# A graph network's last two layers: skip product, bias and edge term move from the finish to the pass and to TensorE

## The chip, the cores and the metric

The kernel runs on one core of a Trainium2 chip. The time is device microseconds of one execution, the median of several runs.

## The reference, cut to what matters

Four residual stages on 3,125 nodes with 128 features and 53,125 edges. The last stage is two transformer convolutions in a row, with four heads of 32 features; the change acts on these.

```python
def conv(x, edge_weight, Wq, bq, Wk, bk, Wv, bv, We, Ws, bs):
    q = (x @ Wq + bq).reshape(n, 4, 32)            # k, v in the same way
    e = (edge_weight[:, None] @ We).reshape(-1, 4, 32)
    alpha = einsum('ehc,ehc->eh', q[dst], k[src] + e) / sqrt(32)
    p = exp(alpha - segment_max(alpha, dst)[dst])
    w = p / segment_sum(p, dst)[dst]
    out = segment_sum((v[src] + e) * w[..., None], dst)
    return out + x @ Ws + bs

h = conv(relu_of_layernorm(x), ...1)     # first of the last two layers
x = x + conv(h, ...2)                    # second
```

## The kernel before

Nodes lie in 25 blocks of 128, edges in tiles of 128, four tiles to a group, 104 groups to a pass. In an attention pass GpSimd issues one indirect gather a tile of key and value rows into a ring of 15 groups; TensorE spreads the query rows to the edges and sums messages by node, transposed, in `numS`. Eight more rows a node, in `extS`, hold for each head the sum of p and the sum of p times the edge weight. After a pass comes the finish: a block of `numS` is turned back, divided by the sum of p, and the skip product and the edge part (edge weight sum times `We`, plus bias, plus x in the last layer) are added. In the first of the two layers the finished rows are turned and made into the key and value table of the next pass, then into its query table; in the second they are stored. GpSimd makes the edge parts after its last gather of the pass.

Of the kernel before, what the change touches and what calls it, by code (L numbers as in the profile page):

```python
# [31 lines left out]
def gnn_stack_kernel(nc, A, out):  # L32
# [11 lines left out]
    N, D = A["x"].shape  # L44
    E = A["src"].shape[0]
    P = 128
# [7 lines left out]
    NBK = -(-N // P)  # L54
    NV = NBK * P
# [27 lines left out]
    with ctx:  # L83
        ctx.enter_context(nc.allow_non_contiguous_dma(reason="columns of a few vectors, and one value for each window"))

        def sb(name, shape, dt=f32):
            return ctx.enter_context(nc.sbuf_tensor(name, shape, dt))
# [4 lines left out]
        def dram(name, shape, dt=f32):  # L92
# [85 lines left out]
        WeH8 = [sb(f"edge_weight_by_head_{i}", [P, 8]) for i in range(2)]  # L178
        WeB = [sb(f"edge_weight_row_{i}", [P, D]) for i in range(2)]
        wecol = sb("edge_weight_columns", [P, 4])  # L180
# [19 lines left out]
        Sl = stage.rearrange("p (g t j) -> p g t j", t=TPG, j=P)  # L200
        edge_part = ring[:, at_part:at_part + NV].rearrange("p (b d) -> p b d", d=D)
        squares = ring[:, at_part:at_part + N]
# [21 lines left out]
        tmpA = msg[:, 1, :, :]  # L224
        tmpB = msg[:, 0, :, :]
        basisW = prod[:, 1, :].rearrange("p (b d) -> p b d", d=D)
# [26 lines left out]

        names = """query_pads_stored tstored0 tstored1 tstored2 tstored3 tstored4 staged_odd part_ready ext_zeroed edge_ready
            spans_ready offsets_ready offsets_read consts_ready edges_zeroed edges_loaded dst_copied pads_stored dst_loaded x_zeroed x_loaded
# [18 lines left out]
        NDL = 16 * (3 * HEADS + 3)  # L274
        NWEIGHTS = 6 + 2 * 11 + 4 + 6
        SBASE = [0, 4 * NG, 5 * NG, NG, 2 * NG, 3 * NG]
# [217 lines left out]
        def _(pool):  # L494
# [58 lines left out]

            def edge_parts(j):

                pool.wait_ge(S["part_ready"], j + 1)
                for b0, b1 in ((0, 1), (1, 3), (3, 6), (6, 10), (10, 15), (15, 20), (20, NBK)):
                    m = b1 - b0
                    part = edge_part[:, b0:b1, :]
                    own.step(pool.tensor_tensor(  # L560
                        part.rearrange("p b (h d) -> p b h d", h=HEADS),
                        WeB[j][:].rearrange("p (h d) -> p h d", h=HEADS).unsqueeze(1).broadcast_to([P, m, HEADS, HD]),
                        exN2[:, b0:b1, 0:4].unsqueeze(3).broadcast_to([P, m, HEADS, HD]), ALU.mult))
                    pool.wait_ge(own.sem, own.value())
                    last = pool.tensor_tensor(part, part, brow[:, 1 + j, :].unsqueeze(1).broadcast_to([P, m, D]), ALU.add)
                    if j == 1:
                        own.step(last)
                        pool.wait_ge(own.sem, own.value())
                        last = pool.tensor_tensor(part, part, xN[:, b0:b1, :], ALU.add)
                    last.then_inc(S["edge_ready"], m)  # L570

            pool.wait_ge(S["idx_ready"], 1)
# [10 lines left out]
            attention_gathers(KV[0], ATT[1])  # L583
            edge_parts(0)
            pool.wait_ge(S["ext_psum"], 2)
            pool.memset(extS[:, 0:NV], 0.0).then_inc(S["ext_zeroed"], 1)
            pool.wait_ge(S["fin_psum"], 4 * NBK)
            pool.memset(numS[:, 0:NV], 0.0).then_inc(S["zeroed"], 1)
            attention_gathers(KV[1], ATT[2])
            edge_parts(1)  # L590


        @block.scalar
        def _(act):
# [14 lines left out]
            for q in range(2):  # L609
                for m, x in enumerate("kvq"):  # L610
                    load(Rq[q][:, m * D:(m + 1) * D], A[f"L3_gnn_W{x}{q + 1}"])
                    load(bq[q][:, m * D:(m + 1) * D], A[f"L3_gnn_b{x}{q + 1}"].unsqueeze(0).broadcast_to([P, D]))
                load(Wsk[q][:], A[f"L3_gnn_Ws{q + 1}"])
                load(wecol[:, q:q + 1], A[f"L3_gnn_We{q + 1}"].rearrange("a d -> d a"))
                load(wecol[:, 2 + q:3 + q], A[f"L3_gnn_bq{q + 1}"].unsqueeze(1))
                load(brow[:, 1 + q, :], A[f"L3_gnn_bs{q + 1}"].unsqueeze(0).broadcast_to([P, D]))
                load(WeB[q][:], A[f"L3_gnn_We{q + 1}"].broadcast_to([P, D]))
            load(basisW, A["L1_gnn_weight"].rearrange("b i o -> i b o"))
# [19 lines left out]
            for q in range(2):  # L638
                act.mul(Rq[q][:, 2 * D:3 * D], Rq[q][:, 2 * D:3 * D], SC)
                act.mul(Rq[q][:, 3 * D:3 * D + 4], QXf[0][:, 512 + 4 * q:516 + 4 * q], SC)  # L640
                act.mul(bq[q][:, 2 * D:3 * D], bq[q][:, 2 * D:3 * D], SC)
                act.mul(bq[q][:, 3 * D:3 * D + 4], QXf[0][:, 520 + 4 * q:524 + 4 * q], SC)
            act.copy(facs[:], neg_iota_p[:].broadcast_to([P, 2])).then_inc(S["wprep_done"], 1)

# [175 lines left out]
            for b in range(NBK):  # L820
                turned(b, 4)
            attention(ATT[2])


        @block.vector
        def _(dve):
# [494 lines left out]
            query_tables(0)  # L1321

            def scaled_rows(b, j):

                dve.wait_ge(S["fin_psum"], (3 + j) * NBK + b + 1)
                if b == 0 or b in (1, 3, 6, 10, 15, 20):
                    dve.wait_ge(S["edge_ready"], j * NBK + next(e for e in (1, 3, 6, 10, 15, 20, NBK) if e > b))
                rden = exN2[:, b, 4:8].unsqueeze(2).broadcast_to([P, HEADS, HD])
                tt(tmpA[:, b % 4, :].rearrange("p (h d) -> p h d", h=HEADS),
                   NU[b % 2][:, 0:P].rearrange("p (h d) -> p h d", h=HEADS), rden, ALU.mult)  # L1330
                tt(tmpB[:, b % 4, :], QXf[b % 2][:, 512:512 + D], edge_part[:, b, :], ALU.add).then_inc(S["fin_used"], 1)

            def summed_rows(b, j):

                dve.wait_ge(S["fin_used"], (3 + j) * NBK + b + 1)
                if j == 0:
                    if b >= 2:
                        dve.wait_ge(S["hT_psum"], 4 * NBK + b - 1)
                    tt(hrow[:, b % 2, :], tmpA[:, b % 4, :], tmpB[:, b % 4, :], ALU.add).then_inc(S["h_row"], 1)
                else:  # L1340
                    tt(xN[:, b, :], tmpA[:, b % 4, :], tmpB[:, b % 4, :], ALU.add).then_inc(S["xo_ready"], 1)

            for j in range(2):
                attention(ATT[1 + j])
                dve.memset(done_mark[:], 0.0).then_inc(S["numT_ready"], 1)
                extras()
                then(dve.tensor_scalar(exN2[:, 0:NBK, 0:4], exN[:, 0:NBK, 0:4], 1e-30, None, ALU.max))
                then(dve.reciprocal(exN2[:, 0:NBK, 4:8], exN2[:, 0:NBK, 0:4]))
                tt(exN2[:, 0:NBK, 0:4], exN[:, 0:NBK, 4:8], exN2[:, 0:NBK, 4:8], ALU.mult).then_inc(S["part_ready"], 1)
                for i in range(NBK + 5):  # L1350
                    if i < NBK:
                        scaled_rows(i, j)
                    if 0 <= i - 1 < NBK:
                        summed_rows(i - 1, j)
                    if j == 0 and 0 <= i - 4 < NBK:
                        stage_table(i - 4, KV[1])
                if j == 0:
                    query_tables(1)
# [3 lines left out]
        def _(pe):  # L1362
# [23 lines left out]
            for q in range(2):  # L1386
                mm(QXf[0][:, 512 + 4 * q:516 + 4 * q], wqT[:, q, :], WeH8[q][:, 4:8])
                last = mm(QXf[0][:, 520 + 4 * q:524 + 4 * q], hrow[:, q, :], WeH8[q][:, 4:8])
            last.then_inc(S["wmul_ready"], 1)
# [35 lines left out]
            def finish_block(b, f):  # L1425
# [10 lines left out]
                if f == 1:  # L1436
                    mm(o, numT[:, w], I[:], stop=False)
                    last = mm(o, hT[:, w], rootW[:], start=False)
                else:
                    last = pe.transpose(o, hT[:, w] if f == 2 else numT[:, w], I[:])  # L1440
                    if f > 2:
                        last = mm(QXf[b % 2][:, 512:512 + D], hT[:, w], Wsk[f - 3][:])
                last.then_inc(S["fin_psum"], 1)

            def norm_tables(f, m, n):
# [17 lines left out]
            def attention(a):  # L1463
# [46 lines left out]
                def node_sums(s):  # L1510

                    c, g = divmod(s, GPC)
                    off = offsets(s, f"off_{k}")
                    pe.wait_ge(S["s_ready"], sb0 + s + 1)
                    pe.wait_ge(S["msg_ready"], b + s + 1)
# [118 lines left out]
            for b in range(NBK):  # L1634
                table_block(b, 3, QUERY[0])
            attention(ATT[1])
            transposes_of_extras(1)
# [7 lines left out]
            for b in range(NBK):  # L1645
                table_block(b, 4, QUERY[1])
            attention(ATT[2])
            transposes_of_extras(2)
# [21 lines left out]
```

## Time and profile before

| | |
|---|---|
| time, median of 3 runs | 3536.64 us (3533.01 to 3540.58) |
| profiled execution: its own time, and its span | 3523.76 us, 3522.0 us |
| busy: PE, DVE, ACT, POOL | 2563.5, 2068.8, 1556.1, 2363.2 us |
| chain that ended last, by engine | POOL 40%, PE 29%, issue 16%, DVE 8% |
| gathers of key and value rows | 832, busy 815.6 us, idle before them 294.4 us |
| first of the two passes, from its first gather's landing to the last | about 2288 to 2829 us |
| its finish, to the next pass's first gather | 2866 to 2909 us |
| second finish, to the end | 3484 to 3522 us |

PE is TensorE, DVE VectorE, ACT ScalarE, POOL GpSimd. A chain is followed back from the last instruction to what released each step; "issue" is time in which the engine waited for nothing that the profile shows.

### The profile page before, as it was taken

To read this page: it belongs to the slowest core of one execution; us is meant where nothing else is said; L and a number is where in the kernel's file an instruction comes from. 1 tells how busy PE (TensorE), PEld (TensorE's weight loads), DVE (VectorE), ACT (ScalarE), POOL (GpSimd) and SP (SyncE) were. 2 spreads that over 40 slices of the span, in tenths; PEclk is the share of its full clock that TensorE was granted. 3 is DMA by queue.
4 is the path that set the end of the run, shared out by engine and by line. 5 is a ranking of instruction groups with operands and counts; after the bars stand their busy time and mean duration, and the time that the engine had idled before them with its cause. 6 is when DMAs were issued, how large, how long until landed. Compare 5 with 4: busy or idle time off the path is not lost.

```text
span 3522.0 us, 52138 instructions
## 1 busy us (share of the span) xinstructions
PE 2563.5 (73%) x15364; PEld 1971.8 (56%) x15364; DVE 2068.8 (59%) x4219; ACT 1556.1 (44%) x3919; POOL 2363.2 (67%) x2449
## 2 busy tenths in 40 slices
PE   3498898864444468888678888567777785777777
PEld 3476676443444446666555565356666664666665
DVE  5265555633332257777567777447777674677777
ACT  2466665510000054444254444346666534666662
POOL 1777777067777737777667777277777727777773
PEclk9988777955555579999879999769999887898997
DMA  5533433222112122222132222176666617666661
GB/s 105 91 84 83 83 81 66 108 88 53 52 52 53 52 69 62 62 63 59 44 90 62 63 62 56 56 210 185 179 182 181 173 44 212 177 182 185 177 179 31
DMA packets 351654, 360.72 MB, mean 102 GB/s; under 512 B 125198, under 2 KB 274389, under 8 KB 351381
## 3 DMA queue, kind: packets, MB, share of 16 engines
q0 software_dynamic: 89600, 211.77, 22.8%
q1 hardware_dynamic: 255638, 143.69, 15.7%
q10 hardware_dynamic: 6148, 1.93, 0.3%
q8 instruction: 139, 2.28, 0.3%
q14 instruction: 129, 1.06, 0.1%
HBM read 327.08 MB, written 30.26 MB: 101 GB/s over the span
## 4 chain that ended last, share of the span: by engine, by line
POOL 40%; PE 29%; issue 16%; DVE 8%; DMA 4%; ACT 2%; SPq 1%; ACTq 1%; DVEq 0%; POOLq 0%
POOL gathered_rows L532 25%; PE QX L1366 17%; POOL gathered_rows L549 15%; PE NU L1366 7%; PE MTB L1366 3%; DMA gathered_rows<-key_value_rows,src_index 2%; DVE gathered_rows L834 1%; ACT normed_block L656 1%; DVE sums_transposed L834 1%; DVE messages L834 1%; PE MID L1366 1%; ACTq L601 1%; DMA gathered_rows<-gcn_rows 1%; DMA open_tiles<-end_ahead_penalty 0%; PE MTB L1399 0%
## 5 line engine op out<-in xcount | busy, mean ns | idle before, releaser
L532 POOL DMA_INDIRECT gathered_rows<-key_value_rows,src_index x832 | 815.6, 980 | 294.4 <-issue 251.8
L549 POOL DMA_INDIRECT gathered_rows<-gcn_rows,src_index x720 | 684.1, 950 | 301.2 <-issue 213.6
L834 DVE TENSOR_TENSOR sums_transposed<-sums_transposed,NU 128x512 f32 x624 | 425.2, 681 | 709.3 <-PE NU L1366 707.3
L1366 PE MATMUL NU<-gathered_rows 128*128 128x128 f32 x2496 | 493.2, 336 | 348.0 <-DMA gathered_rows<-relation_rows,src_relation_index 272.3
L1366 PEld LDWEIGHTS NU<-gathered_rows 128*128 128x128 f32 x2496 | 451.0, 242 | 400.0 <-issue 334.6
L532 POOL DMA_INDIRECT gathered_rows<-gat_rows,src_index x416 | 404.9, 973 | 195.0 <-issue 123.4
L549 POOL DMA_INDIRECT gathered_rows<-relation_rows,src_relation_index x416 | 398.6, 958 | 142.8 <-issue 126.5
L794 ACT ACTIVATE gathered_rows<-iota_window,dst_in_window_by_edge 128x128 f32<-128x128 f32 x832 | 264.8, 389 | 439.9 <-PE NU L1366 436.2
L1366 PE MATMUL NU<-edge_node_onehot,messages 128*128 128x128 f32 x2496 | 452.4, 311 | 9.2 <-DVE messages L834 8.7
L1366 PE MATMUL MTB<-edge_node_onehot,edge_factors 128*8 128x128 f32 (+1 forms) x2496 | 416.8, 294 | 6.1 <-DVE extra_sums_transposed L834 6.0
L1366 PEld LDWEIGHTS NU<-edge_node_onehot,messages 128*128 128x128 f32 x2496 | 407.2, 222 | 24.2 <-issue 15.7
L729 ACT ACTIVATE edge_node_onehot<-iota_window,dst_in_window_by_edge 128x128 f32<-128x128 f32 x1248 | 394.7, 386 | 34.4 <-PE MTB L1366 32.8
L1366 PE MATMUL QX<-query_window,node_edge_onehot 128*128 128x132 f32 (+1 forms) x1248 | 202.5, 303 | 120.5 <-DMA query_window<-query_rows 46.7
L834 DVE TENSOR_TENSOR query_key_products<-QX,gathered_rows 128x512 f32<-128x512 f32 x208 | 142.4, 684 | 250.9 <-DMA gathered_rows<-key_value_rows,src_index 195.7
L1366 PE MATMUL QX<-query_window,gathered_rows 128*128 128x384 bf16 x1120 | 217.6, 345 | 93.2 <-DVE gathered_rows L834 93.2
L1366 PEld LDWEIGHTS MTB<-edge_node_onehot,edge_factors 128*8 128x8 f32 (+1 forms) x2496 | 213.0, 96 | 127.8 <-issue 25.6
L698 ACT ACTIVATE window_distance<-dst_in_window_row,minus_partition 128x512 bf16<-128x512 bf16 x312 | 224.2, 719 | 123.7 <-DMA dst_in_window_row<-dst_in_window 86.5
L1366 PEld LDWEIGHTS QX<-query_window,node_edge_onehot 128*128 128x128 f32 x1248 | 178.0, 219 | 149.1 <-issue 121.0
L834 DVE TENSOR_TENSOR extra_sums_transposed<-extra_sums_transposed,MTB 8x512 f32 (+1 forms) x312 | 209.7, 672 | 83.5 <-PE MTB L1366 81.3
L649 ACT ACTIVATE inverse_deviation<-window_distance,epsilon 128x5 f32<-128x5 f32 (+2 forms) x24 | 7.1, 297 | 551.1 <-DVE window_distance L880 551.1
L1366 PE MATMUL NU<-start_penalty,zero_weights 128*128 128x384 bf16 x624 | 240.1, 385 | 0.0
L709 ACT COPY query_edge_term<-QX 128x16 f32<-128x16 f32 x208 | 38.7, 186 | 390.5 <-DVE query_key_products L834 387.7
(294 smaller groups left out, 4206.4 us busy)
## 6 DMA issues: line engine op xcount, KB each, us to landing
query_window<-query_rows SPq DMA_DIRECT2D x832, 66.0 KB
dst_in_window_row<-dst_in_window SPq DMA_DIRECT2D x156, 256.0 KB
gathered_rows<-key_value_rows,src_index POOLq DMA_INDIRECT x832
relation_rows<-gathered_rows SPq DMA_DIRECT2D x25, 512.0 KB, 2.6
gathered_rows<-gcn_rows,src_index POOLq DMA_INDIRECT x720, 2.5
dst_in_window_row<-src_place_and_block SPq DMA_DIRECT2D x28, 256.0 KB, 4.8
gathered_rows<-gat_rows,src_index POOLq DMA_INDIRECT x416
query_window<-gat_target_scores SPq DMA_DIRECT2D x416, 2.0 KB
```

The lines of the kernel that those rows point to most:

```text
L532: pool.indirect_dma_start(out=rows_of(a, s)[:, t, :], out_offset=None, in_=a["table"], in_offset=bass.IndirectOffsetOnAxis(ap=srcI[:, TPG ...
L549: pool.indirect_dma_start(out=linear_rows(p["k"], k)[:, t, :], out_offset=None, in_=p["table"], in_offset=bass.IndirectOffsetOnAxis(ap=p[" ...
L601: act.dma_start(dst, src).then_inc(S["weights_in1"], 16)
L649: act.activation(rstd[:, s:e], mv[:, s:e, 1], ACT.Sqrt, bias=eps_t[:]).then_inc(S["sqrt_done"], 1)
L656: act.activation(hrow[:, b % 2, :], xN[:, b, :], ACT.Relu, bias=nbias[:, b:b + 1], scale=rstd[:, b:b + 1]).then_inc(S["h_row"], 1)
L698: own.step(act.activation(STa[:, s % 2, :], drow_sb[:, half, q:q + TPG * P], ACT.Square, bias=neg_iota_p[:]))
L709: act.copy(qwe[:, s // GPC % 2, :, TPG * g:TPG * (g + 1)].rearrange("p h t -> p t h"), QX[s % 2][:, :, D:D + HEADS]).then_inc(S["qwe_kept" ...
L729: last = act.activation(to[:, t, :], iota_j[:], ACT.Square, bias=dstP[:, TPG * s + t:TPG * s + t + 1], scale=-1.0)
L794: last = act.activation(to[:, t, :], iota_j[:], ACT.Square, bias=dstP[:, TPG * k + t:TPG * k + t + 1], scale=-1.0)
L834: return dve.tensor_tensor(o, x, y, op)
L1366: return pe.matmul(o, l, r, start=start, stop=stop)
```

## The change

GpSimd no longer makes edge parts. At the head of each of the last two passes TensorE makes the skip product and adds the bias by a second product with a row of ones; VectorE writes the result over `hT` (first layer) or adds it to `xN` (second). In the finish a block of `numS` is multiplied by the identity, and the edge weight sums of the block by `We` laid out by head (8 rows) are added in the same accumulation; VectorE divides once and adds once. The clearing of `extS` before the last pass goes from GpSimd to ScalarE.

```diff
-        WeB = [sb(f"edge_weight_row_{i}", [P, D]) for i in range(2)]
+        WeR = [sb(f"edge_weight_rows_by_head_{i}", [8, D]) for i in range(2)]
...
@@ gpsimd
-            def edge_parts(j):
-                pool.wait_ge(S["part_ready"], j + 1)
-                for b0, b1 in ((0, 1), (1, 3), (3, 6), (6, 10), (10, 15), (15, 20), (20, NBK)):
...
             attention_gathers(KV[0], ATT[1])
-            edge_parts(0)
-            pool.wait_ge(S["ext_psum"], 2)
-            pool.memset(extS[:, 0:NV], 0.0).then_inc(S["ext_zeroed"], 1)
             pool.wait_ge(S["fin_psum"], 4 * NBK)
             pool.memset(numS[:, 0:NV], 0.0).then_inc(S["zeroed"], 1)
             attention_gathers(KV[1], ATT[2])
-            edge_parts(1)
@@ scalar
+                act.copy(WeR[q][:], QXf[1][0:8, D * q:D * (q + 1)])
...
             for b in range(NBK):
                 turned(b, 4)
+            act.wait_ge(S["fin_psum"], 4 * NBK)
+            act.copy(extS[:, 0:NV], zeros_w[0:8, 0:1].broadcast_to([8, NV])).then_inc(S["ext_zeroed"], 1)
             attention(ATT[2])
@@ vector
+            def skip_rows(j):
+                for q in range(NCHK):
+                    dve.wait_ge(S["skip_psum"], NCHK * j + q + 1)
+                    w = slice(*CH[q])
+                    part = NU[q % 2][:, 0:CH[q][1] - CH[q][0]]
+                    if j == 0:
+                        dve.tensor_copy(hT[:, w], part).then_inc(S["skip_used"], 1)
+                    else:
+                        tt(xN_flat[:, w], part, xN_flat[:, w], ALU.add).then_inc(S["skip_used"], 1)
+                dve.wait_ge(S["skip_used"], NCHK * (j + 1))
...
             def scaled_rows(b, j):
                 dve.wait_ge(S["fin_psum"], (3 + j) * NBK + b + 1)
-                if b == 0 or b in (1, 3, 6, 10, 15, 20):
-                    dve.wait_ge(S["edge_ready"], j * NBK + next(e for e in (1, 3, 6, 10, 15, 20, NBK) if e > b))
                 rden = exN2[:, b, 4:8].unsqueeze(2).broadcast_to([P, HEADS, HD])
                 tt(tmpA[:, b % 4, :].rearrange("p (h d) -> p h d", h=HEADS),
-                   NU[b % 2][:, 0:P].rearrange("p (h d) -> p h d", h=HEADS), rden, ALU.mult)
-                tt(tmpB[:, b % 4, :], QXf[b % 2][:, 512:512 + D], edge_part[:, b, :], ALU.add).then_inc(S["fin_used"], 1)
+                   NU[b % 2][:, 0:P].rearrange("p (h d) -> p h d", h=HEADS), rden, ALU.mult).then_inc(S["fin_used"], 1)
 
             def summed_rows(b, j):
...
-                    tt(hrow[:, b % 2, :], tmpA[:, b % 4, :], tmpB[:, b % 4, :], ALU.add).then_inc(S["h_row"], 1)
+                    tt(hrow[:, b % 2, :], tmpA[:, b % 4, :], hT[:, b * P:(b + 1) * P], ALU.add).then_inc(S["h_row"], 1)
                 else:
-                    tt(xN[:, b, :], tmpA[:, b % 4, :], tmpB[:, b % 4, :], ALU.add).then_inc(S["xo_ready"], 1)
+                    tt(xN[:, b, :], tmpA[:, b % 4, :], xN[:, b, :], ALU.add).then_inc(S["xo_ready"], 1)
 
             for j in range(2):
+                skip_rows(j)
                 attention(ATT[1 + j])
...
                 then(dve.reciprocal(exN2[:, 0:NBK, 4:8], exN2[:, 0:NBK, 0:4]))
-                tt(exN2[:, 0:NBK, 0:4], exN[:, 0:NBK, 4:8], exN2[:, 0:NBK, 4:8], ALU.mult).then_inc(S["part_ready"], 1)
@@ tensor
+                pe.transpose(QXf[1][0:8, D * q:D * (q + 1)], WeH8[q][:], I[:])
...
+                elif f > 2:
+                    mm(o, numT[:, w], I[:], stop=False)
+                    last = mm(o, extT[:, w], WeR[f - 3][:], start=False)
                 else:
                     last = pe.transpose(o, hT[:, w] if f == 2 else numT[:, w], I[:])
-                    if f > 2:
-                        last = mm(QXf[b % 2][:, 512:512 + D], hT[:, w], Wsk[f - 3][:])
                 last.then_inc(S["fin_psum"], 1)
+
+            def skip_rows(j):
+                pe.wait_ge(S["fin_used"], (3 + j) * NBK)
+                for q in range(NCHK):
+                    if q >= 2:
+                        pe.wait_ge(S["skip_used"], NCHK * j + q - 1)
+                    m = (CH[q][1] - CH[q][0]) // P
+                    for i in range(m):
+                        o = NU[q % 2][:, i * P:(i + 1) * P]
+                        mm(o, hT[:, CH[q][0] + i * P:CH[q][0] + (i + 1) * P], Wsk[j][:], stop=False)
+                        last = mm(o, ones_row[:], brow[0:1, 1 + j, :], start=False)
+                    last.then_inc(S["skip_psum"], 1)
...
+                    if L3 and s < 2:
+                        pe.wait_ge(S["skip_used"], NCHK * k)
...
+            skip_rows(0)
             attention(ATT[1])
...
+            skip_rows(1)
             attention(ATT[2])
```

## Rows read from the trace of the kernel before

**Rows 1.** Windows: length, busy PE, PEld, DVE, ACT, POOL (instructions), clock, DMA.

```profile
2871.20:2886.90 15.70, 12.31 (x57) 9.63 (x58) 13.22 (x42) 2.39 (x9) 14.84 (x13) 0.80 0.14 51
2886.90:2904.50 17.60, 16.36 (x86) 12.03 (x85) 14.68 (x57) 3.98 (x15) 4.52 (x2) 1.00 0.32 112
2904.50:2930.00 25.50, 9.74 (x54) 7.02 (x52) 7.50 (x28) 4.03 (x8) 16.12 (x17) 0.84 0.70 192
3489.10:3511.70 22.60, 13.36 (x45) 9.12 (x45) 19.74 (x44) 0.00 (x0) 21.25 (x18) 0.50 0.12 35
```

**Rows 2.** Timeline of the last finish: start, duration, engine, line, operation, idle before.

```profile
3489.11 0.29 DVE L834 TENSOR_TENSOR messages<-NU,window_distance 128x128 f32<-128x128 f32 x1 [1.65 <-POOL gathered_rows L569]
...
3505.91 1.35 DVE L834 TENSOR_TENSOR x_rows<-messages 128x128 f32<-128x128 f32 x1
...
3512.15 0.28 DVE L834 TENSOR_TENSOR x_rows<-messages 128x128 f32<-128x128 f32 x1
...
3512.55 0.63 PE L1366 MATMUL QX<-skip_weight,h_transposed 128*128 128x128 f32 x2
```

More of the change, by code:

```diff
@@ L200, in gnn_stack_kernel @@
         Sl = stage.rearrange("p (g t j) -> p g t j", t=TPG, j=P)
-        edge_part = ring[:, at_part:at_part + NV].rearrange("p (b d) -> p b d", d=D)
         squares = ring[:, at_part:at_part + N]
@@ L224, in gnn_stack_kernel @@
         tmpA = msg[:, 1, :, :]
-        tmpB = msg[:, 0, :, :]
+        xN_flat = xN[:].rearrange("p b d -> p (b d)")
         basisW = prod[:, 1, :].rearrange("p (b d) -> p b d", d=D)
@@ L251, in gnn_stack_kernel @@
         QXf = [q[:].rearrange("p t w -> p (t w)") for q in QX]
-        names = """query_pads_stored tstored0 tstored1 tstored2 tstored3 tstored4 staged_odd part_ready ext_zeroed edge_ready
+        names = """query_pads_stored tstored0 tstored1 tstored2 tstored3 tstored4 staged_odd ext_zeroed skip_psum skip_used
             spans_ready offsets_ready offsets_read consts_ready edges_zeroed edges_loaded dst_copied pads_stored dst_loaded x_zeroed x_loaded
@@ L274, in gnn_stack_kernel @@
         NDL = 16 * (3 * HEADS + 3)
-        NWEIGHTS = 6 + 2 * 11 + 4 + 6
+        NWEIGHTS = 6 + 2 * 10 + 4 + 6
         SBASE = [0, 4 * NG, 5 * NG, NG, 2 * NG, 3 * NG]
@@ L552, in linear_gathers @@
                         ).then_inc(lgathered[q % LRING], 16)
-            def edge_parts(j):
-                pool.wait_ge(S["part_ready"], j + 1)
-                for b0, b1 in ((0, 1), (1, 3), (3, 6), (6, 10), (10, 15), (15, 20), (20, NBK)):
[L558 to L570, printed above, removed]
             pool.wait_ge(S["idx_ready"], 1)
@@ L616, in _ @@
                 load(brow[:, 1 + q, :], A[f"L3_gnn_bs{q + 1}"].unsqueeze(0).broadcast_to([P, D]))
-                load(WeB[q][:], A[f"L3_gnn_We{q + 1}"].broadcast_to([P, D]))
             load(basisW, A["L1_gnn_weight"].rearrange("b i o -> i b o"))
```

## Prediction

> What ends a layer here is its finish: once the attention pass is over, 25 blocks are turned on TensorE, and VectorE makes three operations of each, fed by GpSimd's edge parts. Between the passes and at the very end nothing else runs, so a microsecond taken there comes off the end.
>
> At the end, VectorE did 44 operations in 22.6 us, nearly 15 blocks of three, so 1.5 us a block, while GpSimd was busy for 21.25 us [rows 1]. The same 128x128 sum took 1.35 us beside a running GpSimd operation and 0.28 us after it [rows 2]. The change takes GpSimd out, leaves two VectorE operations a block, and lets the first of them start some 1.7 us sooner than 3489.11. TensorE then sets the pace: it gets two fp32 products of 128 columns a block where it had a turn and one product, and one product took 0.63 us at the half clock of this stretch [rows 1, 2]. I estimate 0.9 us a block at half clock and 0.55 at full, about 17.5 us for 25 blocks against 28.5: with the earlier start 12 to 13 us off.
>
> Between the layers the first stretch ran 42 VectorE operations, four a block, in 15.7 us with GpSimd busy for 14.84; the next ran 57 in 17.6 us [rows 1]. Ten blocks at 1.24 us instead of 1.5, and 1.2 us of earlier start, give about 4 us. Together 16.6 us.
>
> The skip products move to the head of each pass, 100 matmul instructions there for skip and bias, at most 31 us at 0.63 us for two. TensorE was busy for only 9.74 of the 25.5 us before the second pass [rows 1, 2], and gathers run ahead by 15 groups, so the pass, which waits for gathers, should catch up.
>
> The strongest way to end slower: if the passes don't catch up, up to 15 us of overflow in each of the two outweighs the gain, and the time is about 3550 us.
>
> I predict 3520 us, range 3510 to 3529; faster by over 0.2% 0.85, within 0.2% 0.11, slower 0.04.

## The result and the profile after

The changed kernel takes 3581.14 us, the median of 4 runs (3579.63 to 3586.72), against 3538.61 us for the kernel before on the same chip (3533.01 to 3541.24): a ratio of 1.0125, 95% interval 1.0108 to 1.0143. It is slower by 42.5 us; 3520 us had been forecast.

The profiled executions lie further apart than the medians, because before's was faster than any of its four timed runs (3523.76 us) and after's was the slowest of its four (3586.72 us). Their spans differ by 62.9 us, 20 more than the medians do, and that difference can be split by GpSimd's gathers, which are the same 832 instructions in both. Each length is worked out from the start of the first and the last gather of a pass in the two timelines:

| stretch | before, us | after, us | difference |
|---|---|---|---|
| start to first gather of the first pass | 2290.17 | 2291.56 | +1.39 |
| first pass, first gather to last | 533.95 | 547.87 | +13.92 |
| last gather to first gather of the second pass (drain, first finish, key and value table) | 84.74 | 112.95 | +28.21 |
| second pass, first gather to last | 532.73 | 547.75 | +15.02 |
| last gather to the end (drain, last finish, store) | 80.41 | 84.77 | +4.36 |

So each pass lost some 14 us, the first finish 28 us, and even the stretch with the last finish, where the gain was forecast, lost 4 (2.0 of them in the finish itself, the rest in the drain ahead of it). The page's busy line and its shares of the chain of waits, after (before: PE 2563.5 us busy, POOL 40% and PE 29% of the chain):

```profile
PE 2696.4 (75%) x15616; PEld 2061.7 (58%) x15616; DVE 2056.1 (57%) x4181; ACT 1558.8 (43%) x3922; POOL 2330.3 (65%) x2413
...
PE 38%; POOL 33%; issue 14%; DVE 7%; DMA 4%; ACT 2%; SPq 1%; DVEq 0%; POOLq 0%; ACTq 0%
```

TensorE has 252 more matmul instructions but 133 us more busy time, so its instructions also got longer. The windows of the kernel after show why: length, busy PE, PEld, DVE, ACT, POOL, granted clock, DMA share and GB/s. They are the head of the first pass, most of the first finish, the head of the second pass, and the last finish.

```profile
2303.00:2335.00 32.00, 32.00 (x90) 22.11 (x90) 4.22 (x7) 5.08 (x8) 24.38 (x26) 0.50 0.62 178
2887.00:2944.00 57.00, 57.00 (x159) 40.16 (x159) 18.63 (x69) 5.85 (x22) 1.09 (x1) 0.50 0.13 46
2965.00:3000.00 35.00, 35.00 (x108) 24.64 (x107) 4.91 (x9) 5.08 (x8) 26.47 (x29) 0.55 0.63 178
3549.00:3581.00 32.00, 31.95 (x89) 21.96 (x88) 10.78 (x45) 0.00 (x0) 0.00 (x0) 0.50 0.16 46
```

In all four TensorE is busy for practically the whole window, and its clock is at or next to the lower of its two levels (0.50 is 1.2 GHz, 1.00 is 2.4 GHz). Before, the second stretch of the first finish ran at 1.00, with TensorE busy 16.36 of 17.60 us [rows 1]; the low clock was not new, though. Before, it stood at 0.50 from 2867.2 to 2877.4 us, at the start of the first finish, and in the last finish [rows 1]. After, it fell at the same point of the first finish and stayed low from 2886.8 to 2965.3 us.

One block of the first finish in TensorE's timeline, before, at the full clock:

```profile
2898.72 0.27 PE L1399 MATMUL MTB<-identity,normed_block 128*128 128x128 f32 x1
2898.83 0.27 PE L1440 MATMUL NU<-identity,sums_transposed 128*128 128x128 f32 x1
2898.94 0.39 PE L1366 MATMUL QX<-skip_weight,h_transposed 128*128 128x128 f32 x2
2899.37 0.68 PE L1366 MATMUL QX<-query_key_value_weights,h_transposed 128*128 128x256 f32 x2
2899.88 0.27 PE L1399 MATMUL MID<-identity,normed_block 128*128 128x128 f32 x1
```

and after:

```profile
2911.12 0.42 PE L1388 MATMUL MTB<-identity,normed_block 128*128 128x128 f32 x1
2911.33 0.63 PE L1354 MATMUL NU<-identity,sums_transposed 128*128 128x128 f32 x2
2911.89 0.79 PE L1354 MATMUL NU<-edge_weight_rows_by_head,extra_sums_transposed 8*128 8x128 f32 x2
2912.62 1.22 PE L1354 MATMUL QX<-query_key_value_weights,h_transposed 128*128 128x256 f32 x2
2913.63 0.42 PE L1388 MATMUL MID<-identity,normed_block 128*128 128x128 f32 x1
```

From one turn of `normed_block` to the next, a block took 1.16 us before and takes 2.51 us now. No row of the block after shows a wait. An fp32 product is two instructions, a transpose one. The product with eight rows of `extra_sums` holds the engine for 0.73 us (2911.89 to 2912.62), as long as one with 128 rows that follows another product (0.72 us in the last finish); the one with 128 rows here, just behind a transpose, takes 0.56.

The last finish, timeline after: VectorE waits 0.96 us for TensorE at every block, and its sum takes 0.28 us where it took 1.35 beside GpSimd [rows 2].

```profile
3562.07 0.80 PE L1354 MATMUL NU<-identity,sums_transposed 128*128 128x128 f32 x2
3562.18 0.29 DVE L813 TENSOR_TENSOR messages<-NU,window_distance 128x128 f32<-128x128 f32 x1 [0.96 <-PE NU L1354]
3562.39 0.28 DVE L813 TENSOR_TENSOR x_rows<-messages,x_rows 128x128 f32<-128x128 f32 x1
...
3562.79 0.79 PE L1354 MATMUL NU<-edge_weight_rows_by_head,extra_sums_transposed 8*128 8x128 f32 x2
...
3563.51 0.80 PE L1354 MATMUL NU<-identity,sums_transposed 128*128 128x128 f32 x2
```

A block takes 1.44 us there (3562.07 to 3563.51), hardly less than the 1.5 us of the first fifteen before, which ran beside GpSimd, and twice the 0.7 us of the last ten, which ran after it had ended (3511.75 to 3518.7). The clock was 0.50 there in both kernels for all but the ends, so the low clock is no difference between the two there.

The head of the first pass, after: the end of the skip products on TensorE, and GpSimd's 15th and 16th group of gathers.

```profile
2333.38 0.80 PE L1354 MATMUL NU<-skip_weight,h_transposed 128*128 128x128 f32 x2
2334.10 0.79 PE L1354 MATMUL NU<-bias_rows,ones_row 1*128 1x128 f32 x2
2334.82 3.89 PE L1354 MATMUL QX<-query_window,node_edge_onehot 128*128 128x132 f32 x16
```

```profile
2365.40 0.94 POOL L531 DMA_INDIRECT gathered_rows<-key_value_rows,src_index  x1 [0.30 <-issue]
2377.39 0.94 POOL L531 DMA_INDIRECT gathered_rows<-key_value_rows,src_index  x1 [11.04 <-DVE messages L813]
```

The skip products ran from 2300.63 to 2334.82 us, 34.2 us. The kernel before spread its first query rows at 2315.61 us, so the first step of the pass came 19.2 us later. GpSimd went on until the ring of 15 groups was full, then waited 11.04 us for the first messages, which alone make room. Before, it had no such wait. The groups after that did not make it up.

### The profile page after: what moved, and what is told of

Its sections match the earlier page's. It is cut to its first block, busy times and chain, and to the rows that moved or that the text cites. A ratio compares the mean times of both kernels' runs of the same rounds, so it can differ in the third digit from the quotient of the medians.

```text
span 3584.9 us, 52547 instructions
## 1 busy us (share of the span) xinstructions
PE 2696.4 (75%) x15616; PEld 2061.7 (58%) x15616; DVE 2056.1 (57%) x4181; ACT 1558.8 (43%) x3922; POOL 2330.3 (65%) x2413
## 4 chain that ended last, share of the span: by engine, by line
PE 38%; POOL 33%; issue 14%; DVE 7%; DMA 4%; ACT 2%; SPq 1%; DVEq 0%; POOLq 0%; ACTq 0%
PE QX L1354 19%; POOL gathered_rows L531 18%; POOL gathered_rows L548 15%; PE NU L1354 12%; PE MTB L1354 5%; DMA gathered_rows<-key_value_rows,src_index 1%; DVE gathered_rows L813 1%; PE MID L1354 1%; DVE sums_transposed L813 1%; ACT normed_block L633 1%; DMA query_window<-gat_target_scores 1%; SPq L435 1%; DVE query_key_products L813 0%; DMA gathered_rows<-gcn_rows 0%; PE MTB L1388 0%
```

## Experiments

Two theories. **Clock:** the change put long dense streams of fp32 products on TensorE, which run at the half clock, and that is the loss. **Work:** the new products are simply more work than the turns they replace, at whatever clock. Added work that was meant to bring the full clock back should tell them apart. The first four experiments ran beside the kernel before at 3533.7 us, the last two on another chip beside it at 3530.35 us, so differences are taken to the kernel before that ran beside each.

### Work added in the finishes

```diff
+            def filler(bank, at, n):
+                for _ in range(n):
+                    mm(bank[:, at:at + 384], zeros_w[:], fpen[:, 1:TPG, :].rearrange("q c p -> q (c p)"))
...
                 elif f > 2:
+                    filler(NU[b % 2], P, 2)
                     mm(o, numT[:, w], I[:], stop=False)
```

> The changed kernel with work added: in both finishes, ahead of the two products of every block, two bf16 products of 384 columns of zeros into columns of the bank that nobody reads. Clock theory: the finishes are slow because TensorE holds the half clock through them (2.51 us a block in the first, 1.45 us in the last); the added products bring the full clock back, a block then takes about 1.3 and 0.75 us, some 28 and 12 us less, so about 3541 us against 3581 without them. Work theory (the products that replaced turns are simply more work than before): the added ones cost about 0.3 us each at half clock, 15 us for each finish, so about 3611 us.

Measured: 3594.09 us (3570.25 to 3607.22), ratio to before 1.0161 (1.0108 to 1.0213). By its time the work theory is nearer, and the clock theory's 3541 us is missed; but its four runs lie 37 us apart, and the two finishes of the profiled execution differ. Windows of the first finish and of the last:

```profile
2920.00:2960.00 40.00, 40.00 (x115) 27.68 (x116) 10.71 (x39) 3.30 (x13) 0.00 (x0) 0.50 0.11 40
...
3566.00:3590.00 24.00, 24.00 (x136) 17.07 (x137) 10.95 (x46) 0.00 (x0) 0.00 (x0) 1.00 0.17 50
```

Both are dense throughout; one has the half clock and one the full. By the split that the table above uses, the stretch with the first cost 44.6 us more than before's, the one with the last 3.6 us less. So the added products do not always bring the full clock back, which I had expected of them, but the stream can hold it.

### Work added at the heads

```diff
                     for i in range(m):
+                        filler(MID, 0, 2)
                         o = NU[q % 2][:, i * P:(i + 1) * P]
```

> The changed kernel with the same two added bf16 products of zeros for every block of the skip products at the head of both passes, into a bank that is idle there; the finishes as changed. Clock theory: a head of 34 us at half clock becomes about 19 us at full clock, the gathers no longer stall at the 15th group (14 us in each pass), so about 3553 us. Work theory: each head gets 15 us longer and each stall with it, about 3611 us.

Measured: 3566.17 us (3560.44 to 3581.07), ratio 1.0108 (1.0076 to 1.0141). That is 15 us faster than the changed kernel, or 10 by what each lost to the kernel before (32.5 and 42.5 us), although TensorE does 100 more matmuls. The work theory had it 30 us slower, and no run came near that; the gain is a third to a half of the 28 us that the clock theory gave, and the intervals of the two ratios overlap, so its size is uncertain. Window of the first head:

```profile
2301.00:2318.00 17.00, 17.00 (x98) 12.13 (x96) 2.77 (x4) 5.08 (x8) 12.75 (x14) 1.00 0.72 209
```

The head ran at the full clock to its end, and the first pass lost 4.7 us to before's instead of 13.9, the second 2.7 instead of 15.0. The first finish, without added work, stayed at 0.50 and kept its loss (25.9 us).

### Work added in both places

Both edits above together.

> Both additions together. Clock theory: the savings add up, about 3513 us, below the kernel before (3539). Work theory: about 3641 us.

Measured: 3574.92 us (3556.68 to 3599.62), ratio 1.0131 (1.0071 to 1.0190). Neither theory's time; the runs scatter over 43 us. This profile gives the cleanest comparison of all, since its first finish executes the very instructions that the first experiment's does, at the full clock:

```profile
2893.00:2920.00 27.00, 25.13 (x128) 18.15 (x128) 13.93 (x50) 6.47 (x15) 3.83 (x3) 1.00 0.28 95
```

A block in TensorE's timeline here:

```profile
2888.21 0.27 PE L1388 MATMUL MID<-identity,normed_block 128*128 128x128 f32 x1
2888.32 0.49 PE L1354 MATMUL NU<-start_penalty,zero_weights 128*128 128x384 bf16 x2
2888.64 0.38 PE L1354 MATMUL NU<-identity,sums_transposed 128*128 128x128 f32 x2
2888.96 0.48 PE L1354 MATMUL NU<-edge_weight_rows_by_head,extra_sums_transposed 8*128 8x128 f32 x2
2889.37 0.70 PE L1354 MATMUL QX<-query_key_value_weights,h_transposed 128*128 128x256 f32 x2
2889.91 0.27 PE L1388 MATMUL MTB<-identity,normed_block 128*128 128x128 f32 x1
```

and in the first experiment:

```profile
2908.98 0.42 PE L1388 MATMUL MTB<-identity,normed_block 128*128 128x128 f32 x1
2909.20 0.85 PE L1354 MATMUL NU<-start_penalty,zero_weights 128*128 128x384 bf16 x2
2909.84 0.64 PE L1354 MATMUL NU<-identity,sums_transposed 128*128 128x128 f32 x2
2910.40 0.79 PE L1354 MATMUL NU<-edge_weight_rows_by_head,extra_sums_transposed 8*128 8x128 f32 x2
2911.12 1.22 PE L1354 MATMUL QX<-query_key_value_weights,h_transposed 128*128 128x256 f32 x2
2912.14 0.42 PE L1388 MATMUL MID<-identity,normed_block 128*128 128x128 f32 x1
```

1.70 us a block against 3.16 us. The stretch between the passes came out 6.8 us above before's here and 44.6 us there: 38 us between the two levels of the clock on one instruction stream. Less the 0.32 us of the added products, a block at the full clock would take some 1.4 us (an estimate from these rows), against 1.16 before and 2.51 after. The last finish and the second head had it the other way round (13.0 us above before's and 22.1 us of loss, at the half clock).

### The heads left out

```diff
-            skip_rows(0)
             attention(ATT[1])
...
-            skip_rows(1)
             attention(ATT[2])
```

> The changed kernel without the skip products and biases at the head of the two passes; they are left out of the computation altogether. If the head's length is what stalls the gathers at the 15th group, each pass gets back its 14 us and the time is about 3553 us, the finishes keeping the rest of the loss. If the passes make up for the head on their own, as the forecast had it, the time stays near 3581 us.

Measured: 3563.21 us (3556.74 to 3568.39), ratio 1.0082 (1.0054 to 1.0111). That is 29.5 us above the kernel before beside it, where the changed kernel was 42.5 above its own: the heads cost some 13 us (18 by the plain times), less than 28. The second pass takes as long as before's (0.0 us), the first 7.0 us more; why is open. The finishes keep their losses, 26.1 and 4.8 us.

### One transpose a block in the finishes

```diff
-                elif f > 2:
-                    mm(o, numT[:, w], I[:], stop=False)
-                    last = mm(o, extT[:, w], WeR[f - 3][:], start=False)
                 else:
                     last = pe.transpose(o, hT[:, w] if f == 2 else numT[:, w], I[:])
```

> The changed kernel with a block of the sums turned by one transpose in both finishes, as before, in place of the two accumulated products; the edge term is left out of the computation, the skip products at the heads stay. If it is these products at the half clock that stretch the finishes, the first finish loses the 28 us it gained (2.51 us a block back to 1.3 or less) and the last one falls from 1.45 to about 0.6 us a block, 20 us: about 3533 us against 3581. If TensorE holds the half clock through the finish whatever it computes there, a first-finish block still takes about 1.6 us and the time is about 3545 us. If the finishes were long for another reason, such as the order of VectorE's two operations, the time stays near 3581 us.

Measured: 3531.25 us (3526.89 to 3545.18, 10 runs) against 3530.35 us before, ratio 1.0004 (0.9986 to 1.0021). The changed kernel had lost 42.5 us to the kernel before, this one loses 0.9, so some 42 us are gone (50 by the plain times), as expected if the products are what stretches the finishes. The last finish in TensorE's timeline, 21 blocks in a merged row:

```profile
3520.07 9.08 PE L1429 MATMUL NU<-identity,sums_transposed 128*128 128x128 f32 x21 [0.17 <-DVE messages L813]
```

0.43 us a block, set by VectorE's two operations; that stretch is 22.0 us shorter than before's. The first finish is 7.6 us longer than before's, 20.6 us less than with the two products; most of its blocks still ran at the half clock, 1.79 us each, so the second clause of the expectation (the half clock whatever TensorE computes) came true there in part.

### One transpose a block, and no heads

> The same, and the skip products and biases at the heads left out as well, so that of the change only the leaving of GpSimd's edge parts and of VectorE's third operation remains; edge term, skip product and bias are left out of the computation. If the forecast was right on that part (17 us) and wrong only on what TensorE pays, the time is about 3517 us, 17 us below the kernel before (3534 on this chip). If GpSimd's edge parts were worth nothing, it comes out at 3534 us or above.

Measured: 3509.07 us (3507.20 to 3517.12), ratio to before 0.9940 (0.9923 to 0.9957), 21 us faster. So the leaving of GpSimd's edge parts was worth about what the forecast gave it, but not where it was forecast: the last stretch is 19.3 us shorter than before's, and the stretch between the passes 1.2 us longer. Windows of the first finish here:

```profile
2878.00:2900.00 22.00, 19.95 (x53) 11.71 (x54) 10.56 (x40) 3.44 (x13) 0.00 (x0) 0.56 0.17 60
2900.00:2922.00 22.00, 17.98 (x80) 11.57 (x81) 13.88 (x49) 5.66 (x12) 7.19 (x6) 1.00 0.45 141
```

Even with the products gone the first 22 us run near the half clock, at 1.79 us a block. In the second window a block takes 1.16 us, as before the change, and TensorE waits 0.25 us in each for ScalarE's copy of the turned rows, so fewer VectorE operations did not shorten a block there:

```profile
2899.85 0.70 PE L1353 MATMUL QX<-query_key_value_weights,h_transposed 128*128 128x256 f32 x2 [0.24 <-ACT h_transposed L639]
2901.01 0.70 PE L1353 MATMUL QX<-query_key_value_weights,h_transposed 128*128 128x256 f32 x2 [0.25 <-ACT h_transposed L639]
```

## Why the prediction was wrong

**The main cause.** The kernel became slower because work was moved from GpSimd and VectorE to TensorE, in places where TensorE then ended everything and ran at the half clock. In the finish after the first of the two attention passes, a block of 128 nodes went from 1.16 us at the full clock to 2.51 us at the half clock, which stretched the gap between the passes by 28.2 us between the profiled executions of the two kernels. With the two products of each finish block replaced by the one transpose of before (the edge term left out), the kernel took 3531.25 us, level with the 3530.35 us of the kernel before on the same chip, where the changed kernel had lost 42.5 us to its own (3581.14 against 3538.61): some 42 us hang on these products. The skip products at the heads of the passes are the smaller part: left out alone, they brought the loss from 42.5 to 29.5 us (3563.21 against 3533.7), and left out on top of the finish products, they brought 22 us (3531.25 to 3509.07).

**Work and clock are both in it.** In the first finish the two products are four instructions a block where a transpose and a product had been three, so at one clock the stretch grows a little. A kernel with two added products of zeros in each finish block held the half clock in the first finish and took 3.16 us a block; with the same products added at the heads too, the same finish instructions held the full clock and took 1.70 us, 38 us apart over the stretch. Less the added products that is some 1.4 us a block at the full clock (an estimate), so of the 1.35 us that a block grew by, about 0.2 is work and the rest clock. In the last finish the clock was at its lower level before the change too, and what the finish itself lost there (2.0 us) is the price of the products at that level. With added products at the heads only, the kernel took 3566.17 us though TensorE did more, and the heads that ran at the full clock cost the passes 4.7 and 2.7 us instead of 13.9 and 15.0.

**The step that failed: TensorE's price in the finishes.** The forecast said that in the last finish TensorE would set the pace with two products a block, at 0.9 us for the pair at half clock and 0.55 at full. It did set the pace, but the pair took 1.44 us at half clock, 0.72 each from start to start, and 0.83 at full; the clock fell after the third block and did not rise again. The forecast had read 0.63 us off the trace before, the duration of one product at the half clock, and gave two of them 0.9 us without a reason; even two durations are 1.26. (The 25 blocks before, which it put at 28.5 us, took 29.6 in the trace, from 3489.11 to 3518.7; that changes little.) So the stretch with the last finish, forecast 12 to 13 us shorter, came out 4.4 us longer in the profiled pair. For the first finish the forecast counted VectorE's operations alone and put TensorE's price at nothing; that is the larger miss, 28.2 us lost against 4 us expected back.

**The step on the heads failed too.** The forecast priced a head at 31 us at most and said the passes would catch up, since gathers run 15 groups ahead. That buffer of 15 groups is emptied only by messages, and the first of these came after 14 groups of query rows had been spread. The skip products took 34.2 us where the engine had had 15.95 us idle before the first spreading of query rows; the pass started 19.2 us late, GpSimd stalled 11.04 us at the 16th group, and neither pass made it up (13.9 and 15.0 us). The slower way that the forecast named, two heads that are not made up, put the time at 3550 us; it did happen, in the two passes, but it was given a chance of 0.04 and is the smaller part of the loss.

**The part that held in its total: GpSimd's leaving.** With edge term, skip product and bias all left out, so that only GpSimd's and VectorE's savings remain, the kernel took 3509.07 us, 21 us less than before (ratio 0.9940, 0.9923 to 0.9957), near the forecast's 17. VectorE's sum of two operands took 0.28 us where it had taken 1.35 beside a GpSimd operation. That the totals agree is partly luck: the forecast was 12 to 13 us in the last finish and 4 between the passes, and it came out at 19.3 and at 1.2 lost. In the last finish VectorE set a pace of 0.43 us a block there, not TensorE at 0.7. Between the passes TensorE's clock was low for 23.9 us with one transpose a block (10.2 us before the change), at 1.79 us a block, and at the full clock a block took 1.16 us as before, with TensorE waiting 0.25 us in each for ScalarE; so the VectorE operation that left was not what set the pace.

**What stays open.** What decides whether such a stream gets the full clock wasn't settled. In the changed kernel's profile it fell 1.7 and 2.7 us after the products of a finish had begun, with the engine busy, and in neither finish did it come back before the stretch of products ended. The kernel before had the same fall in both finishes; in its first the clock was back after 10.2 us, in which TensorE was busy for 7.37, and with one transpose in place of the two products after 30.7 us, or 23.9 with the heads left out too. The same instructions ran at either level in two executions. The added products were meant to force the full clock; at the heads they got it in three of the four heads profiled with them, in the finishes in two of four.

## What to carry to other kernels

Before work is moved to TensorE, price it by the start-to-start spacing of a dense stream of the same form at the half clock, and only then ask which engine ends the stage: a product with an identity in place of a transpose is two instructions for one, and eight rows cost as much as 128. A buffer that runs ahead hides a late start only if what frees it does not wait for that same start. Taking work off one engine shortens a stage only as far as the next engine's pace: here a block of the first finish took 1.16 us at the full clock with three VectorE operations for the sums and with two.

## What the runs showed of the hardware

- **A dense TensorE stream at the half clock.** In the changed kernel the first finish kept TensorE busy for 57.00 of 57.00 us at a granted clock of 0.50; before, with short waits in the loop, it was busy 16.36 of 17.60 us at 1.00. The Trainium skill's page "TensorE: Matmul & The Clock Gate", in "Part 1: The HAM clock gate", says that the throttled clock is the default and that activity releases it. By that rule the dense stretch should have run at the full clock; the trace doesn't agree, and the measurement decides.
- **fp32 products in a dense stream.** A product of 128 columns that follows another product took 0.72 us from start to start at the half clock and 0.41 at the full, with 128, 8 or one row of operand alike; one of 128 rows just behind a transpose or a bf16 product took 0.56 and 0.32. A 128x128 transpose took 0.21 and 0.11.
- **VectorE beside GpSimd.** In the last finish before, a sum with both operands in SBUF took 1.35 us beside a GpSimd operation, and 0.28 once GpSimd had ended. The sum just ahead of the slow one, with one operand in PSUM and beside the same GpSimd operation, took 0.27:

```profile
3505.72 0.27 DVE L834 TENSOR_TENSOR messages<-QX,gathered_rows 128x128 f32<-128x128 f32 x1
```

  The Trainium skill's page "GPSIMD Engine Reference", in "1. Specifications", lists GpSimd's SBUF interfaces as shared with VectorE, with contention for VectorE instructions that have two SBUF inputs. This trace agrees: 1.35 against 0.27 us.
